# Four layer norms computed by chunks inside the stages that produce their input, and causal attention's high parts cast from PSUM

## The chip, the cores and the metric

The kernel runs on all 8 cores of one Trainium2 chip. Every core runs the same program over all 2048 tokens of 128 features for the first five blocks and keeps its own 256 rows at the end. The metric is the device time in microseconds (us) of the slowest core; it counts from the first to the last instruction and a little around them.

## The reference

The reference is a chain of eight residual blocks on x (1 x 2048 x 128, f32). Each block first takes a layer norm over the 128 features, without a gain; the feed-forward network (FFN) takes a second one inside, with gain and shift:

```
norm(x) = (x - mean) / sqrt(var + 1e-5)
x = x + linear_attention(norm(x))
x = x + ffn(norm(x))              # 0.5 * silu(h @ w1 + b1) @ w2 + its own input, h = gain * norm(input) + shift
x = x + delta_rule(norm(x))       # 64-row chunks, 4 heads, input + (alpha * o) @ Wr
x = x + ffn(norm(x))              # the same weights
x = x + causal_attention(norm(x)) # 16 heads of 8 features, 2048 x 2048 scores a head, softmax
x = x + experts(norm(x))          # router over 16 experts in 4 groups, 4 chosen, and a shared expert
x = x + bilinear_attention(norm(x))
x = x + experts(norm(x))
```

## The kernel before

Activations stay in SBUF as X (the stream), U (the norm's output) and UT (U turned, features on partitions), 16 tiles of 128 tokens, in NC = 4 chunks of TC = 4 tiles. The program is a row of stages. Each stage is one or more blocks; inside a block every engine has its own instruction list, written out by hand, with waits on semaphores, and a block ends when every engine has reached its end.

In front of every stage stands `layernorm` (from L67), a block of its own. VectorE takes `bn_stats` of the 16 tiles (L103), works out the variance in two groups of 8 tiles by seven small operations (L110 to L129) that stand between the statistics of the other group, GpSimd takes the inverse root by a power (L186, 8 columns at a time), VectorE normalises tile by tile into U (L134), TensorE turns each tile (L207) and ScalarE copies the four turned chunks to UT (L201). For the FFN (`inner`) there follow a second variance, a second root (L189) and a scaling on ScalarE (L197), and VectorE copies to UT with gain and shift (L155). The same block issues the loads of the following stage's weights on SP (L92).

The FFN (`ffn`, from L491) runs over the chunks: TensorE's `up(c + 1)`, four products of 512 columns (L534), stands ahead of `down(c)`, 16 products of 128 columns (L543); ScalarE applies silu (L560); VectorE prepares X + U + bias (L570, L572) and adds the result to X (L576). All 128-column f32 products make two TensorE records each, transposes one.

The delta rule's last part ("dro", L1448 to L1481) and causal attention's projection (`project`, L1253) do the same for their output: turn, copy on ScalarE, product, add to X on VectorE (L1481, L1298).

Causal attention's preparation ("cap", L842 to L942) projects to queries, keys and values (L884), adds the bias (L926), turns the result (L891) in twelve groups of four transposes, and ScalarE copies each group to `flat` (L906), spread over the columns. Queries and keys are then split into three bf16 parts: ScalarE casts all 2048 columns to the high part (L911), VectorE takes the rest (L938), casts it to the middle part (L940) and takes the low part (L942). SP copies the parts by 24 DMAs (L833) to the rows that the score products read (`stack`). The block's end waits until they have landed (L861). The next block, `quads`, computes the scores and the softmax.

## Time and profile before

| | |
|---|---|
| Median of 3 runs | 1536.61 us (1535.32 to 1589.27) |
| Profiled execution's own time | 1526.74 us |
| Its span (core 1, the slowest of 8: 1508.0 to 1524.6 us) | 1524.6 us |
| PE busy | 1226.1 us (80%) |
| DVE busy | 1019.1 us (67%) |
| ACT busy | 624.9 us (41%) |
| POOL busy | 363.4 us (24%) |

PE is TensorE, DVE VectorE, ACT ScalarE, POOL GpSimd, SP the engine that issues DMAs; PEld is TensorE's load of stationary operands, "PEq", "SPq" an engine's instruction queue. In core 1 the stages around the change lie at 190 to 236 us (first FFN and the norm behind it), 454 to 481 us (the delta rule's output and the norm behind it), 481 to 524 us (second FFN and norm), 524 to 565 us (causal attention's preparation) and 1036 to 1058 us (projection and norm). The busy shares are averages over stages with different limits, so each of these stretches has to be read by itself. "Granted clock" is the share of TensorE's full 2.4 GHz that it was given: 1.00 or 0.50 (1.2 GHz), or a mean between them over a window.

### The profile page before, as it was taken

Reading aid. Unit: us, or ns where it says so; the run is one execution under the profiler, and the core shown is the slowest. Engines: PE = TensorE matmul, PEld = TensorE weight load, DVE = VectorE, ACT = ScalarE, POOL = GpSimd, SP = SyncE. Lnnn points to the kernel's source line nnn. Section 1 sums busy time; section 2 is a strip of 40 time slices with the busy share of each in tenths; the row PEclk is TensorE's granted clock in tenths of the full one; section 3 lists DMA queues with packets and bytes.
Section 4 is the critical chain, followed back from the end, with each engine's and each line's share of the span. In section 5 each row is a group of like instructions: output and inputs, shape, how many; then the busy total and the mean of one; then the engine's idle time right before and its main releaser. Section 6 shows DMA issues by size and latency. Waiting matters only on the chain. (4 is left out here: it accounts for less than half of the span.)

```text
span 1524.6 us, 28747 instructions; the slowest of 8 cores (1508.0 to 1524.6 us)
## 1 busy us (share of the span) xinstructions
PE 1226.1 (80%) x11134; PEld 665.0 (44%) x11134; DVE 1019.1 (67%) x2309; ACT 624.9 (41%) x1228; POOL 363.4 (24%) x292
## 2 busy tenths in 40 slices
PE   3686386999976756898888888886797798999984
PEld 1232155998864521222222222224575353455553
DVE  3899636778744556799878896515864674777743
ACT  1111234010113142568777777762673003354433
POOL 1756405312101200010112001011001370244440
PEclk8999585999967965799999999985898899999996
DMA  4000100000000021000100200003000110000001
GB/s 128 0 0 0 30 6 11 4 4 4 4 2 1 20 41 40 4 1 1 25 19 2 43 2 1 1 1 115 1 1 15 35 35 0 2 1 2 2 1 43
DMA packets 14487, 24.58 MB, mean 16 GB/s; under 512 B 5328, under 2 KB 9360, under 8 KB 13840
## 3 DMA queue, kind: packets, MB, share of 16 engines
q1 hardware_dynamic: 14352, 22.75, 5.7%
q8 instruction: 89, 1.46, 0.4%
q14 instruction: 46, 0.38, 0.1%
HBM read 16.22 MB, written 0.13 MB: 11 GB/s over the span
## 5 line engine op out<-in xcount | busy, mean ns | idle before, releaser
L1166 ACT ACTIVATE caq_pt<-caq_s 128x512 f32<-128x512 f32 (+3 forms) x640 | 298.1, 540 | 94.1 <-PE caq_s L1104 47.6
L1241 DVE TENSOR_REDUCE caq_most<-caq_s 128x1 f32<-128x512 f32 x384 | 236.8, 681 | 54.3 <-PE caq_s L1091 53.7
L1104 PE MATMUL caq_s<-ca_qs,ca_ks 49*128 49x512 bf16 (+3 forms) x640 | 182.7, 367 | 58.3 <-ACT caq_pt L1166 43.8
L1091 PE MATMUL caq_s<-ca_ks,ca_qs 48*128 48x512 bf16 (+3 forms) x640 | 181.6, 378 | 17.8 <-PEq L40 10.8
L1129 PE MATMUL caq_pv<-caq_pt,ca_vh 128*32 128x512 f32 (+3 forms) x1280 | 163.2, 585 | 0.0
L1104 PEld LDWEIGHTS caq_s<-ca_qs,ca_ks 49*128 49x128 bf16 x640 | 49.0, 95 | 229.8 <-ACT caq_pt L1166 191.8
L1238 DVE CUSTOM_DVE_ANT_0 caq_seen<-caq_s,ca_later 128x128 f32<-128x128 f32 (+3 forms) x256 | 112.3, 487 | 52.2 <-PE caq_s L1091 51.4
L1211 POOL TENSOR_TENSOR caq_rden<-caq_fin,caq_minus 128x16 f32<-128x16 f32 x16 | 46.4, 2903 | 414.1 <-ACT caq_fin L1186 414.1
L2112 POOL TENSOR_TENSOR ahead_room<-ahead_room 128x512 f32<-128x512 f32 x56 | 77.6, 1385 | 141.6 <-ACT ahead_room L2091 141.6
L2120 DVE TENSOR_REDUCE bas_most<-bas_s 128x2 f32<-128x1024 f32 x64 | 77.7, 1222 | 39.4 <-PE bas_s L1975 39.4
L2091 ACT ACTIVATE ahead_room<-bas_s 128x1024 f32<-128x1024 f32 x64 | 65.5, 1024 | 89.0 <-PE bas_s L1993 89.0
L1091 PEld LDWEIGHTS caq_s<-ca_ks,ca_qs 48*128 48x128 bf16 x640 | 48.7, 96 | 58.2 <-DVE caq_most L1241 31.8
L1989 PE MATMUL bas_s<-ba_qT,ba_kT 64*128 64x256 f32 x512 | 68.8, 388 | 2.6 <-ACT ahead_room L2091 1.2
L2016 PE MATMUL bas_pv<-ahead_room,ba_v 128*64 128x256 f32 x512 | 69.0, 390 | 0.1
L456 POOL TENSOR_TENSOR la_sq<-la_st,la_phi 128x512 f32<-128x512 f32 x36 | 55.1, 1537 | 42.5 <-DVE la_st L386 40.8
L275 PE MATMUL la_acc<-la_sq,la_pick 128*128 128x512 f32 x72 | 43.1, 694 | 22.4 <-POOL la_sq L456 22.4
L1989 PEld LDWEIGHTS bas_s<-ba_qT,ba_kT 64*128 64x128 f32 x512 | 45.6, 187 | 13.8 <-ACT ahead_room L2091 6.2
L1903 POOL TENSOR_TENSOR ba_kT<-bak_by_cos,bak_by_sin 128x512 f32<-128x512 f32 x32 | 40.5, 1268 | 38.2 <-DVE bak_by_sin L1883 38.2
L1572 PE MATMUL drr_bank<-drr_AT,drr_ma 64*64 64x64 f32 x1280 | 49.2, 219 | 0.0
L1572 PE MATMUL drr_bank<-drr_A,drr_mt 64*64 64x64 f32 x1280 | 47.1, 221 | 2.6 <-POOL drr_AT L1545 1.8
L655 PE MATMUL m_z<-m_down,m_hT 128*128 128x128 f32 x360 | 46.2, 278 | 2.1 <-issue 2.1
L655 PEld LDWEIGHTS m_z<-m_down,m_hT 128*128 128x128 f32 x360 | 43.8, 194 | 5.5 <-issue 5.5
(401 smaller groups left out, 2300.2 us busy)
## 6 DMA issues: line engine op xcount, KB each, us to landing
bak_w<-in_ba_w SPq DMA_DIRECT2D x8, 320.0 KB
...
```

The lines of the kernel that those rows point to most:

```text
L655: mm = nc.tensor.matmul(z[c % 2][:, i, :], hT[c % 2][:, b, i * P:(i + 1) * P], down[:, b, :], start=(b == 0), stop=(b == NB - 1))
L1091: nc.tensor.matmul(ring(("maxima", m))[:, 0:width], qs[q % 2][rows(h, ROWS), h // 2, i * P:(i + 1) * P], ks[q % 2][rows(h, ROWS), h // 2, ...
L1104: mm = nc.tensor.matmul(s2[j % WRING][:, lo:CH], ks[q % 2][rows(h, ROWS + 1), h // 2, k * P:(k + 1) * P], qs[q % 2][rows(h, ROWS + 1), h / ...
L1129: mm = nc.tensor.matmul(pv[h * VW:(h + 1) * VW, lo:CH], vh[q % 2][:, k, h, :], pt[n % SLOTS][:, h, lo:CH], start=k == 0, stop=n == last_ce ...
L1166: nc.scalar.activation(pt[n % SLOTS][:, h, lo:CH], s2[j % WRING][:, lo:CH], ACT.Exp, scale=scale).then_inc(S("exp"), 1)
L1238: nc.vector.tensor_tensor_reduce(seen[n % 2][:, 0:width], ring(("maxima", m))[:, 0:width], later[:, CH - width:CH], 1.0, -3e38, ALU.add, A ...
L1241: nc.vector.tensor_reduce(dst, ring(("maxima", m))[:, 0:width], AX.X, ALU.max).then_inc(S("freed"), 1)
L1572: mm = nc.tensor.matmul(dst[rows(q), h, :], still[rows(q), h, :], moving[rows(q), h, :], start=True, stop=True)
L1989: nc.tensor.matmul(s2[:, h, k, :], kT[head(h), p, (KT * m + k) * P:(KT * m + k + 1) * P], qT[head(h), p, :], start=k == 0, stop=False)
L2016: mm = nc.tensor.matmul(pv[p % 2][head(h), 0:OWN], v[:, KT * m + k, p, head(h)], pt[n % SLOTS][:, h, k, :], start=m == 0 and k == 0, stop= ...
L2112: pool.tensor_tensor(total, pt[(n - 1) % SLOTS][:, :, 0, :] if m == 1 else total, pt[n % SLOTS][:, :, 0, :], ALU.add).then_inc(S("acc"), 1)
L2120: nc.vector.tensor_reduce(most[p % 2][:, t, c, :], scores(j), AX.X, ALU.max).then_inc(S("most"), 1)
```

## The change

A class `Norm` holds the norm's steps for one chunk of four tiles. Four of the norms lose their block and are done by chunks in the block that writes X: the one before the delta rule in the first FFN, the one before causal attention in the second FFN, the one before the second FFN (with its inner norm) in "dro", and the one before the first experts in `project`. The roots take four columns at a time. Before a chunk's norm VectorE finishes the statistics and variance of the next chunk. The loads of the following weights are issued at the start of the FFN blocks and of `project`.

In causal attention's preparation the high parts of queries and keys are cast by ScalarE straight from the turned PSUM banks, and VectorE takes the rest from the same banks, group by group, with a buffer each for queries and keys (U serves for the keys); the low part of the queries goes to GpSimd. The six groups of stacking DMAs have a new order, and TensorE waits for them at its first score product instead of at the block's end.

```diff
+    def statistics(self, dve, c):
+        for i in range(TC * c, TC * (c + 1)):
+            self.nc.vector.bn_stats(self.stats[:, i, :], self.G["X"][:, i, :]).then_inc(self("stats"), 1)
+    def variance(self, dve, c):
+        tt, ts, stt = self.nc.vector.tensor_tensor, self.nc.vector.tensor_scalar, self.nc.vector.scalar_tensor_tensor
+        s = slice(TC * c, TC * (c + 1))
+        dve.wait_ge(self("stats"), TC * (c + 1))
+        tt(self.mdiff[:, s], self.stats[:, s, 1], self.stats[:, s, 4], ALU.subtract).then_inc(self("mdiff"), 1)
+        tt(self.msum[:, s], self.stats[:, s, 1], self.stats[:, s, 4], ALU.add).then_inc(self("msum"), 1)
+        tt(self.squares[:, s], self.stats[:, s, 2], self.stats[:, s, 5], ALU.add).then_inc(self("squares"), 1)
+        dve.wait_ge(self("mdiff"), c + 1)
+        stt(out=self.spread[:, s], in0=self.mdiff[:, s], scalar=0.25, in1=self.mdiff[:, s],
+            op0=ALU.mult, op1=ALU.mult).then_inc(self("spread"), 1)
+        dve.wait_ge(self("msum"), c + 1)
+        ts(self.mean[:, s], self.msum[:, s], 0.5, None, ALU.mult).then_inc(self("mean"), 1)
+        dve.wait_ge(self("squares"), c + 1)
+        dve.wait_ge(self("spread"), c + 1)
+        stt(out=self.var[:, s], in0=self.squares[:, s], scalar=1.0 / P, in1=self.spread[:, s],
+            op0=ALU.mult, op1=ALU.add).then_inc(self("var"), 1)
+        dve.wait_ge(self("var"), c + 1)
+        ts(self.ve[:, s], self.var[:, s], LN_EPS, None, ALU.add).then_inc(self("ve"), 1)
+    def root(self, pool, c):
+        s = slice(TC * c, TC * (c + 1))
+        pool.wait_ge(self("ve"), c + 1)
+        pool.tensor_tensor(self.rstd[:, s], self.ve[:, s], self.G["mhalf"][:, 0:TC], ALU.pow).then_inc(self("rstd"), 1)
+    def normalise(self, dve, c):
+        dve.wait_ge(self("mean"), c + 1)
+        dve.wait_ge(self("rstd"), c + 1)
+        for i in range(TC * c, TC * (c + 1)):
+            self.nc.vector.tensor_scalar(self.G["U"][:, i, :], self.G["X"][:, i, :], self.mean[:, i:i + 1], self.rstd[:, i:i + 1],
+                                         ALU.subtract, ALU.mult).then_inc(self("u"), 1)
...
+    def inner_norm(self, act, c):
+        act.wait_ge(self("rstd2"), c + 1)
+        act.wait_ge(self("u"), TC * (c + 1))
+        for i in range(TC * c, TC * (c + 1)):
+            self.nc.scalar.activation(self.H[:, i, :], self.G["U"][:, i, :], ACT.Copy,
+                                      scale=self.rstd2[:, i:i + 1]).then_inc(self("h"), 1)
+    def turn(self, pe, c, bank):
+        pe.wait_ge(self("h" if self.inner else "u"), TC * (c + 1))
+        for i in range(TC):
+            mm = self.nc.tensor.transpose(bank[:, i * P:(i + 1) * P], self.H[:, TC * c + i, :], self.G["ident"][:, :])
+        mm.then_inc(self("turned"), 1)
+    def scaled_features(self, dve, c, bank):
+        dve.wait_ge(self("turned"), c + 1)
+        self.nc.vector.tensor_scalar(self.G["UT"][:, bass.ts(c, CH)], bank[:, :], self.gain, self.shift, ALU.mult,
+                                     ALU.add if self.shift is not None else ALU.bypass).then_inc(self("ut"), 1)
+    def features(self, act, c, bank):
+        act.wait_ge(self("turned"), c + 1)
+        self.nc.scalar.activation(self.G["UT"][:, bass.ts(c, CH)], bank[:, :], ACT.Copy).then_inc(self("ut"), 1)
...
-        layernorm(nc, G, name + "ln", [], True, G["ffn_gain"][:, 0:1], G["ffn_shift"][:, 0:1], quantised if dequantise else None)
         if dequantise:
+            layernorm(nc, G, name + "ln", [], True, G["ffn_gain"][:, 0:1], G["ffn_shift"][:, 0:1], quantised)
             with nc.Block() as block:
...
+        after = Norm(nc, G, S, "after", False)
+        turned = [S.ps(f"turned{n}", [P, CH]) for n in range(2)]
         with nc.Block() as block:
+            @block.sync
+            def _(sp):
+                for dst, src in loads:
+                    sp.dma_start(dst, src).then_inc(S("loaded"), 16)
+                sp.wait_ge(S("loaded"), 16 * len(loads))
...
                     mm.then_inc(S("z"), 1)
 
+                def turn(c):
+                    if c >= 2:
+                        pe.wait_ge(after("ut"), c - 1)
+                    after.turn(pe, c, turned[c % 2])
                 up(0)
                 for c in range(NC):
                     if c + 1 < NC:
                         up(c + 1)
                     down(c)
+                    if c:
+                        turn(c - 1)
+                turn(NC - 1)
...
+                    if c >= 2:
+                        after.features(act, c - 2, turned[c % 2])
+                for c in range(NC - 2, NC):
+                    after.features(act, c, turned[c % 2])
+            @block.gpsimd
+            def _(pool):
+                for c in range(NC):
+                    after.root(pool, c)
...
+                    dve.wait_ge(S("x"), c + 1)
+                    after.statistics(dve, c)
+                    after.variance(dve, c)
+                    if c:
+                        after.normalise(dve, c - 1)
+                after.normalise(dve, NC - 1)
...
+        if not weights:
+            weights = ExpertWeights(S, W)
+            layernorm(nc, G, name + "ln", weights.loads, False, ahead=weights.matrices)
+        up, down, gate, bias, tri, trig = weights.up, weights.down, weights.gate, weights.bias, weights.tri, weights.trig
...
-            left = y[:, :, :].rearrange("p i f -> p (i f)")
+            left = [x[:, :, :].rearrange("p i f -> p (i f)") for x in (y, G["U"])]
+            spread = lambda x, n: x.rearrange("r (p j) -> r j p", j=NT)[:, 4 * (n % 4):4 * (n % 4) + 4, :]
...
-                    for s, g, name in ((0, 0, "high"), (0, 1, "middle"), (1, 2, "high"), (0, 2, "low"), (1, 1, "middle"), (1, 0, "low")):
-                        sp.wait_ge(R(name), s + 1)
-                        stack(sp, 0, s, g, R("rows"))
-                    sp.wait_ge(R("rows"), 16 * (4 + 2 * PARTS * HEADS))
+                    sp.wait_ge(R("rows"), 16 * 4)
+                    for s, g, name, value in ((0, 0, "high", 4), (0, 1, "middle", 1), (1, 2, "high", 8), (1, 1, "middle", 2),
+                                              (0, 2, "low0", 1), (1, 0, "low1", 1)):
+                        sp.wait_ge(R(name), value)
+                        stack(sp, 0, s, g, S("first_stack"))
...
+                    pool.wait_ge(R("middle"), 1)
+                    pool.tensor_tensor(parts[:, 0, 2, :], left[0], parts[:, 0, 1, :], ALU.subtract).then_inc(R("low0"), 1)
...
-                        nc.scalar.activation(flat[:, n // 4, :].rearrange("r (p j) -> r j p", j=NT)[:, 4 * (n % 4):4 * (n % 4) + 4, :],
-                                             turned[n % 4][:, :, :], ACT.Copy).then_inc(R("flat"), 1)
-                    def high(s):
-                        act.wait_ge(R("flat"), 4 * (s + 1))
-                        nc.scalar.activation(parts[:, s, 0, :], flat[:, s, :], ACT.Copy).then_inc(R("high"), 1)
-                    for s in range(3):
-                        for n in range(4 * s, 4 * s + 4):
-                            flattened(n)
-                        if s < 2:
-                            high(s)
+                        nc.scalar.activation(spread(flat, n), turned[n % 4][:, :, :], ACT.Copy).then_inc(R("flat"), 1)
+                    def high(n):
+                        act.wait_ge(R("turned"), n + 1)
+                        nc.scalar.activation(spread(parts[:, n // 4, 0, :], n), turned[n % 4][:, :, :], ACT.Copy).then_inc(R("high"), 1)
+                    for n in range(8):
+                        high(n)
+                    for n in range(8, 12):
+                        flattened(n)
...
-                        dve.wait_ge(R("high"), s + 1)
-                        if s:
-                            dve.wait_ge(R("low"), s)
-                        nc.vector.tensor_tensor(left[:, :], flat[:, s, :], parts[:, s, 0, :], ALU.subtract).then_inc(R("left"), 1)
-                        dve.wait_ge(R("left"), s + 1)
-                        nc.vector.tensor_copy(parts[:, s, 1, :], left[:, :]).then_inc(R("middle"), 1)
-                        dve.wait_ge(R("middle"), s + 1)
-                        nc.vector.tensor_tensor(parts[:, s, 2, :], left[:, :], parts[:, s, 1, :], ALU.subtract).then_inc(R("low"), 1)
-        quads(nc, G, stack, qs, ks, vh, vall, later, pick, block_mask, y, SCALE)
-        project(nc, G, y, wproj, bproj)
+                        for n in range(4 * s, 4 * s + 4):
+                            dve.wait_ge(R("high"), n + 1)
+                            nc.vector.tensor_tensor(spread(left[s], n), turned[n % 4][:, :, :], spread(parts[:, s, 0, :], n),
+                                                    ALU.subtract).then_inc(R("left"), 1)
+                        dve.wait_ge(R("left"), 4 * (s + 1))
+                        nc.vector.tensor_copy(parts[:, s, 1, :], left[s]).then_inc(R("middle"), 1)
+                    dve.wait_ge(R("middle"), 2)
+                    nc.vector.tensor_tensor(parts[:, 1, 2, :], left[1], parts[:, 1, 1, :], ALU.subtract).then_inc(R("low1"), 1)
...
+                    if m == 0:
+                        pe.wait_ge(first_stack, 16 * 2 * PARTS * HEADS)
...
+def project(nc, G, y, wproj, bproj, weights):
...
+        after = Norm(nc, G, R, "after", False)
+        features = [R.ps(f"features{n}", [P, CH]) for n in range(NC)]
         with nc.Block() as block:
+            @block.sync
+            def _(sp):
+                for dst, src in weights.loads:
+                    sp.dma_start(dst, src).then_inc(R("loaded"), 16)
+                weights.matrices(sp)
+                sp.wait_ge(R("loaded"), 16 * len(weights.loads))
...
+                for c in range(NC):
+                    after.turn(pe, c, features[c])
...
+            after = Norm(nc, G, R, "after", True, G["ffn_gain"][:, 0:1], G["ffn_shift"][:, 0:1])
+            features = [R.ps(f"features{n}", [P, CH]) for n in range(NC)]
...
+                    for c in range(NC):
+                        after.turn(pe, c, features[c])
...
+                    for c in range(NC):
+                        after.inner_norm(act, c)
...
+                        after.statistics(dve, c)
+                        after.variance(dve, c)
+                        if c:
+                            after.normalise(dve, c - 1)
+                            after.second_variance(dve, c - 1)
+                    after.normalise(dve, NC - 1)
+                    after.second_variance(dve, NC - 1)
+                    for c in range(NC):
+                        after.scaled_features(dve, c, features[c])
...
-        ffn(nc, G, W, "f1", True)
-        delta_rule(nc, G, W)
-        ffn(nc, G, W, "f2", False)
-        causal_attention(nc, G, W)
+        with Stage(nc, "dw") as D:
+            weights = DeltaWeights(D, W)
+            ffn(nc, G, W, "f1", True, weights.loads)
+            delta_rule(nc, G, weights)
         with Stage(nc, "ahead") as A:
             ahead = Ahead(A, W)
-            experts(nc, G, W, "m1", ahead)
+            with Stage(nc, "ew") as E:
+                experts_weights = ExpertWeights(E, W)
+                with Stage(nc, "cw") as C:
+                    weights = CausalWeights(C, W)
+                    ffn(nc, G, W, "f2", False, weights.loads)
+                    causal_attention(nc, G, W, weights, experts_weights)
+                experts(nc, G, W, "m1", experts_weights, ahead)
```

The order in the first FFN on TensorE; f_hid is `up`, f_z is `down`, drln_turned and f_turned are the norm's transposes. Before:

```order
L534 MATMUL f_hid<-UT,w 128x512 x8
L543 MATMUL f_z<-w,f_y 128x128 x16
L534 MATMUL f_hid<-UT,w 128x512 x4
L543 MATMUL f_z<-w,f_y 128x128 x16
L534 MATMUL f_hid<-UT,w 128x512 x4
L543 MATMUL f_z<-w,f_y 128x128 x32
L527 UNCONDITIONAL_BRANCH
L203 UNCONDITIONAL_BRANCH
L207 MATMUL drln_turned<-ident,U 128x128 x16
L88 UNCONDITIONAL_BRANCH
L1375 UNCONDITIONAL_BRANCH
L1382 MATMUL drp_ps<-dr_ww,UT 128x128 x16
```

Now:

```order
L634 MATMUL f_hid<-UT,w 128x512 x8
L643 MATMUL f_z<-w,f_y 128x128 x16
L634 MATMUL f_hid<-UT,w 128x512 x4
L643 MATMUL f_z<-w,f_y 128x128 x16
L570 MATMUL f_turned<-ident,U 128x128 x4
L634 MATMUL f_hid<-UT,w 128x512 x4
L643 MATMUL f_z<-w,f_y 128x128 x16
L570 MATMUL f_turned<-ident,U 128x128 x4
L643 MATMUL f_z<-w,f_y 128x128 x16
L570 MATMUL f_turned<-ident,U 128x128 x8
L621 UNCONDITIONAL_BRANCH
L1555 UNCONDITIONAL_BRANCH
L1562 MATMUL drp_ps<-dw_ww,UT 128x128 x16
```

The transposes of chunks 0 and 1 stand between two chunks of the FFN's own products, those of 2 and 3 at the end; the 16 of the separate norm are gone.

The order in the same block on VectorE, from one chunk's add to X to the next chunk. Before:

```order
L576 SCALAR_TENSOR_TENSOR X<-f_z,f_xub 128x512
L570 TENSOR_TENSOR f_xu<-X,U 128x512
L572 TENSOR_TENSOR f_xub<-f_xu,hb 128x512
L576 SCALAR_TENSOR_TENSOR X<-f_z,f_xub 128x512
L570 TENSOR_TENSOR f_xu<-X,U 128x512
L572 TENSOR_TENSOR f_xub<-f_xu,hb 128x512
```

Now (f_after_... are the norm's small tiles, U its output):

```order
L693 SCALAR_TENSOR_TENSOR X<-f_z,f_xub 128x512
L513 BN_STATS f_after_stats<-X 128x6 x4
L519 TENSOR_TENSOR f_after_mdiff<-f_after_stats 128x4
L520 TENSOR_TENSOR f_after_msum<-f_after_stats 128x4
L521 TENSOR_TENSOR f_after_squares<-f_after_stats 128x4
L523 SCALAR_TENSOR_TENSOR f_after_spread<-f_after_mdiff 128x4
L526 TENSOR_SCALAR f_after_mean<-f_after_msum 128x4
L529 SCALAR_TENSOR_TENSOR f_after_var<-f_after_squares,f_after_spread 128x4
L532 TENSOR_SCALAR f_after_ve<-f_after_var 128x4
L543 TENSOR_SCALAR U<-X,f_after_mean,f_after_rstd 128x128 x4
L687 TENSOR_TENSOR f_xu<-X,U 128x512
L689 TENSOR_TENSOR f_xub<-f_xu,hb 128x512
```

Between the add to X of chunk c and the preparation of chunk c + 1 there are now the statistics and seven small operations of chunk c, and then the normalisation of chunk c - 1, for which the transposes wait.

The order on ScalarE in causal attention's preparation. Before:

```order
L906 ACTIVATE cap_flat<-cap_turned 128x4x128 x4
L911 ACTIVATE ca_parts<-cap_flat 128x2048
L906 ACTIVATE cap_flat<-cap_turned 128x4x128 x4
L911 ACTIVATE ca_parts<-cap_flat 128x2048
L906 ACTIVATE cap_flat<-cap_turned 128x4x128 x4
L920 ACTIVATE ca_vall<-cap_turned 128x512 x4
```

Now:

```order
L621 UNCONDITIONAL_BRANCH
L1046 UNCONDITIONAL_BRANCH
L1054 ACTIVATE ca_parts<-cap_turned 128x4x128 x8
L1050 ACTIVATE cap_flat<-cap_turned 128x4x128 x4
L1062 ACTIVATE ca_vall<-cap_turned 128x512 x4
```

The two casts of 2048 columns are gone, and eight of the twelve copies from the turned banks are now the casts.

## Rows read from the trace of the kernel before

**Rows 1.** The page, part 5: a group's operation, busy us, mean ns.
```profile
L456 POOL TENSOR_TENSOR la_sq<-la_st,la_phi 128x512 f32<-128x512 f32 x36 | 55.1, 1537 | 42.5 <-DVE la_st L386 40.8
```

**Rows 2.** Timeline, first FFN, core 1: start us, us, engine, line, operation, idle before.
```profile
208.60 3.73 PE L543 MATMUL f_z<-w,f_y 128*128 128x128 f32 x32
212.17 3.60 PE L534 MATMUL f_hid<-UT,w 128*128 128x512 f32 x8
212.45 0.69 DVE L576 SCALAR_TENSOR_TENSOR X<-f_z,f_xub 128x512 f32<-128x512 f32 x1 [4.99 <-PE f_z L543]
215.61 7.31 PE L543 MATMUL f_z<-w,f_y 128*128 128x128 f32 x64
```

**Rows 3.** The same timeline, the norm behind the first FFN and the next stage.
```profile
224.49 1.65 DVE L103 BATCH_NORM_STATS2 drln_stats<-X 128x6 f32<-128x128 f32 x8 [0.77 <-PEq L40]
228.39 0.17 DVE L110 TENSOR_TENSOR drln_msum<-drln_stats 128x8 f32<-128x8 f32 x1
229.16 0.17 DVE L129 TENSOR_SCALAR drln_ve<-drln_var 128x8 f32<-128x8 f32 x1
229.79 4.19 DVE L134 TENSOR_SCALAR U<-X,drln_mean,drln_rstd 128x128 f32<-128x128 f32 x16 [0.46 <-POOL drln_rstd L186]
234.54 0.60 ACT L201 ACTIVATE UT<-drln_turned 128x512 f32<-128x512 f32 x1 [0.43 <-PE drln_turned L207]
235.93 3.75 PE L1382 MATMUL drp_ps<-dr_ww,UT 128*128 128x128 f32 x16 [1.43 <-PEq L40]
```

**Rows 4.** Instructions of line L186, the inverse roots on GpSimd: ns min/median/max.
```profile
L186 POOL TENSOR_TENSOR m1ln_rstd<-m1ln_ve,mhalf x2: 1635/1664/1693, 1049.9 to 1051.5; 128x8 f32<-128x8 f32 x2
L186 POOL TENSOR_TENSOR m2ln_rstd<-m2ln_ve,mhalf x1: 706/706/706, 1491.3 to 1491.3; 128x2 f32<-128x2 f32 x1
```

**Rows 5.** Timeline of TensorE in linear attention, around a wait for GpSimd.
```profile
68.27 1.13 PE L275 MATMUL la_acc<-la_sq,la_pick 128*128 128x512 f32 x2 [1.33 <-POOL la_sq L456]
71.58 2.08 PE L275 MATMUL la_acc<-la_sq,la_pick 128*128 128x512 f32 x2 [2.19 <-POOL la_sq L456]
```

**Rows 6.** Windows: busy us of each engine (x instructions), granted clock, DMA share, GB/s.
```profile
223.00:226.00 3.00, 0.00 (x0) 0.00 (x0) 2.21 (x9) 0.00 (x0) 0.00 (x0) 0.84 0.10 25
466.00:470.00 4.00, 0.00 (x0) 0.00 (x0) 3.86 (x26) 0.00 (x0) 1.22 (x1) 0.67 0.01 2
484.00:486.00 2.00, 2.00 (x5) 0.83 (x4) 0.00 (x0) 1.24 (x2) 0.00 (x0) 0.89 0.00 0
```

**Rows 7.** Delta rule's output by tile (ns, first and last start), then the timeline.
```profile
L1481 DVE TENSOR_TENSOR X<-dro_z,dro_xu x4: 691/692/692, 458.5 to 463.1; 128x512 f32<-128x512 f32 x4
473.66 4.90 ACT L197 ACTIVATE f2ln_H<-U,f2ln_rstd 128x128 f32<-128x128 f32 x16 [11.84 <-POOL f2ln_rstd L189]
480.78 8.93 PE L534 MATMUL f_hid<-UT,w 128*128 128x512 f32 x16 [1.69 <-PEq L40]
```

**Rows 8.** Timeline, causal attention's projection and the first router.
```profile
1040.44 0.69 DVE L1298 TENSOR_TENSOR X<-cao_z,cao_xb 128x512 f32<-128x512 f32 x1 [1.67 <-PE cao_z L1279]
1057.91 1.86 PE L662 MATMUL m_logits<-m_gate,UT 128*128 128x16 f32 x8 [1.58 <-PEq L40]
```

**Rows 9.** Timeline, second FFN's end to causal attention's first scores; last, a wait of SP.
```profile
510.97 0.69 DVE L576 SCALAR_TENSOR_TENSOR X<-f_z,f_xub 128x512 f32<-128x512 f32 x1 [1.55 <-PE f_z L543]
523.71 10.56 PE L884 MATMUL cap_proj<-ca_wqkv,UT 128*128 128x384 f32 x32 [1.43 <-PEq L40]
539.29 1.91 ACT L911 ACTIVATE ca_parts<-cap_flat 128x2048 bf16<-128x2048 f32 x1
541.23 7.55 SPq L833 DMA_DIRECT2D ca_qs<-ca_parts  x8
554.21 6.60 SPq L833 DMA_DIRECT2D ca_ks<-ca_parts  x8
564.90 0.40 PE L1091 MATMUL caq_s<-ca_ks,ca_qs 48*128 48x128 bf16 x4 [10.76 <-PEq L40]
SPq L844 <- DMA ca_ks<-ca_parts: 3.1, 1, 3.1
```

143 lines of the change are left out of this document (101 added, 42 removed).

## The prediction

> **What bounds the kernel now.** I first read the page's busy shares: TensorE 80%, VectorE 67%, an average that decides nothing. What counts is each stretch that the change touches, so I read the timeline of core 1 there. In the FFN [rows 2] `up` (8 records in 3.60 us) starts at 212.17, just as `down` of 208.60 (3.73 us) is ending, and the next `down` follows it at once: TensorE is never idle, while VectorE sat idle for 4.99 us before its add. The FFN is bound by TensorE, and any wait put between its products lengthens it. Behind it [rows 3] the order turns around: VectorE runs statistics, small operations and normalisation from 224.49 on, TensorE has only transposes, and the next stage's products start at 235.93. Here the chain is add, statistics, variance, root, normalise, turn, copy, block boundary. In causal attention's preparation [rows 9] SP is the one: its 24 DMAs are issued one after another from 541.23 to 554.21 + 6.60 = 560.81, then it waits 3.1 us for their landing, and the scores start at 564.90.
>
> **The FFN's tail (gain).** The last `down` ends at 215.61 + 7.31 = 222.92 [rows 2]; the delta rule's products start at 235.93 [rows 3], 13.0 us later. Now from the end of that `down`: 0.12 us to VectorE (208.60 + 3.73 to 212.45 [rows 2]), add 0.69, four statistics 0.83 (1.65 / 2), seven small operations 0.94 (228.39 to 229.16 + 0.17) [rows 3], a root of four columns, four normalisations 1.05 (4.19 / 4), four transposes at the slow clock 0.94 (4 x 3.75 / 16; a transpose makes one record), a copy 0.60, a boundary 0.79 (234.54 + 0.60 to 235.93) [rows 3]. The root takes 1.66 us for 8 columns and 0.71 for 2 [rows 4]; on the line between them 4 columns take 1.02, with those two as bounds. With 0.08 us for each of seven hand-overs the sum is 7.6 us. The normalisation of chunk 2 (1.05) lies beside the root. The gain is 5.4 us. Behind the second FFN the same chain stands against 523.71 - 510.87 = 12.8 us (the last add starts 0.1 behind `down`) [rows 9], a gain of 5.2. **-10.6 us** for both.
>
> **The FFN's middle (loss).** On TensorE the transposes of chunk c - 1 stand behind `down(c)` and ahead of `up(c + 2)`. They wait for the normalisation of c - 1, and VectorE does that after the add, statistics and variance of chunk c, which need `down(c)`. So TensorE finishes `down(c)` and stands: 0.12 + 0.69 + 0.83 + 0.94 + 1.05 and three hand-overs, 3.8 us. Behind TensorE's wait are queued `up(c + 2)` and `down(c + 1)`, for which silu on ScalarE waits in turn. The four transposes themselves take 0.46 us (4 x 7.31 / 64) [rows 2]. This happens behind `down(1)` and `down(2)` of each FFN, four times: 4 x 4.27 = **+17.1 us**. The bounds are narrow, since each piece is a row: 3.4 to 4.2 us a wait.
>
> **TensorE's clock in those waits.** No FFN row shows such a wait, so its price is bounded. In linear attention two products took 1.13 us before a wait of 2.19 us and 2.08 us behind it [rows 5]: the clock fell in a shorter gap than 3.8. Behind the first FFN it fell about 2.1 us after the last product (granted 0.84 over 223 to 226) [rows 6]. But behind the delta rule's output, where the last add started at 463.1 [rows 7], a window without any product still shows 0.67 from 466 to 470 [rows 6], a fall some 4 us late. Once fallen, the first 16 records of the second FFN took 8.93 us from 480.78 [rows 7], against 2 x 3.60 at full clock [rows 2]: 1.7 us lost, and the granted 0.89 over 484 to 486 [rows 6] puts the rise at 484.4, 3.7 us in, so 1.8 lost. I take 1.8 and 0.5 for transposes at the slow clock, four times: **+9.2 us**. The bounds are 0 (the clock stays) and 4.1 each (it needs twice as long; 3.75 us of products from 235.93 passed without any rise [rows 3]).
> The Trainium skill, "TensorE: Matmul & The Clock Gate", section "HAM oscillation - how this bites in real kernels", describes loops whose matmul bursts are parted by waits: the clock is lost in every iteration, and the warm-up paid each time instead of once. By that rule the sum has all four prices; without it the sum would be 9.2 us lower. Rows 5 speak for it, the late fall in rows 6 against it.
> Causal attention's projection now starts 7.6 us after the last product instead of directly behind sixteen transposes. Before it ran at full clock (0.33 us a record, 10.56 / 32) [rows 9]. I charge one more warm-up, **+1.8 us** (0 to 3.6). The delta rule's first products were at the slow clock already.
>
> **Delta rule's output and the norm behind it.** VectorE becomes the bound from the first add at 458.5 [rows 7]. A chunk costs 0.69 + 0.83 + 0.94 + 1.05, three dependent small operations of the second variance 0.5 and hand-overs 0.1, together 4.1 us, the first 2.5 (no normalisation yet). That gives 458.5 + 2.5 + 3 x 4.1 = 473.3. Then the last chunk: 1.05 + 0.5, root 1.02, four scalings 1.22 (4.90 / 16 x 4) [rows 7], transposes 0.94, a VectorE copy 0.81 (a PSUM operation of 512 columns; estimate from the 0.69 add), boundary 0.8 and hand-overs 0.6: 480.3 against 480.78. **-0.5 us** (bounds -2 and +2): what the removed block saved, the doubled number of small operations takes.
>
> **Projection and the first router.** The same way: 1040.44 + 2.5 + 3 x 3.6 = 1053.7, then 1.05 + 0.94 + 0.60 + 0.9 + 0.4 = 1057.6, against 1057.91 [rows 8]. **-0.3 us** (-1.5 to +2). The weights' loads cost nothing in either version: SP issues them beside VectorE's work, and nothing waits for SP there.
>
> **Causal attention's preparation.** The first stacking DMA left at 541.23, as the cast of 1.91 us ended [rows 9]. Four direct casts take the place of the four copies, so SP starts 1.9 us earlier. The 24 issues remain and are continuous; SP stays the bound. VectorE's parts and the queries' low part on GpSimd hide behind it: on GpSimd 2048 columns take at most 4 x 1.54 = 6.2 us [rows 1], and SP asks for them 16 DMAs (about 13 us) after its start. The block boundary (560.81 + 3.1 = 563.9 to 564.90, 1.0 us) now runs beside the landing: 0.9 more. **-2.8 us**; bounds -4.5 and, if the spread bf16 casts are slow, 0.
>
> **Sum**: 17.1 + 9.2 + 1.8 - 10.6 - 0.5 - 0.3 - 2.8 = **+13.9 us** on the profiled execution's 1526.7, that is 1540.6. The median of the runs lies 9.9 us above that execution, at 1536.6; the forecast for it is 1550.5 us.
>
> **Rivals.**
> Clock kept (20%): the waits are there, but the clock holds. For it: the late fall in rows 6. Against: rows 5. It gives 13.9 - 9.2 - 1.8 = +2.9, 1539.5 us.
> Faster (12%): the transposes' wait costs nothing, as if the normalisation of chunk c - 1 were over before TensorE ends `down(c)`. VectorE's 4.99 us of idle time a chunk would hold it. The point from which it decides is the order on VectorE: the normalisation would have to stand before the add of chunk c; the listed order puts it behind. Then 4 x 0.46 - 10.6 - 3.6 = -12.4, 1524.2 us.
> Clock slow to return (12%): each of the five warm-ups costs another 1.8, +22.9, 1559.5 us. The cold products from 235.93 speak for it, the second FFN's start against it.
> The small parts don't do what they say (6%): slow spread casts eat the earlier DMAs, and the two VectorE-bound joints gain nothing: +3.6 on the forecast, +17.5, 1554.1 us.
>
> **How the numbers follow.** The forecast has 50%. The range 1534 to 1560 takes in it and all rivals but the faster one, with some room for the bounds of the middle terms. Within 2% of 1536.6 means 1505.9 to 1567.3, about what a measurement of this kernel can tell from no change. The faster rival ends inside that; beyond it on the fast side I leave 1%, on the slow side, slow warm-ups with the upper bounds of the other terms, 4%.
>
> **What would show it.** In the changed kernel's FFNs, TensorE idle for 3.8 us before the transposes behind `down(1)` and `down(2)`, released by VectorE's normalisation, and the granted clock at 0.50 for 3 to 4 us behind each; each FFN from its first product to the end of the last `down` about 13 us longer; then 7.6 us to the next stage. VectorE without gaps between the adds in "dro" and the projection. SP's first stack 1.9 us earlier against the projection's end. The prediction is wrong if TensorE has no idle time before those transposes, or if the FFN's products keep their pace behind it.

## The result, and the profile after

The changed kernel is slower, by less than 2%: ratio to the kernel before 1.0121 (95% interval 1.0086 to 1.0156), and 1.0159 (1.0141 to 1.0178) when it was run once more beside the experiments. On the 1536.6 us shown before that is 1555.2 us; the profiled execution took 1553.46 us (span 1551.6, core 0; 1540.5 to 1551.6 over the cores). The median of its five runs, 1572.13 us, is no measure of it: in three of the five the cores of a die ran at a lower clock. The forecast was 1550.5 us.

The second ratio is the one that the stages bear out. Between the second profiles of both kernels (`before_again`, `after_again`) the median span of the cores grew from 1518.0 to 1542.1 us, by 24.1; 1.0159 is 24.4 us, 1.0121 only 18.6. The three runs of before that the first ratio rests on took 1535.3 to 1539.0 us, its profiled execution 1526.7, and the medians of before beside the experiments are 1527.4 to 1532.4 us.

The table gives stages as medians over the eight cores, worked out from the traces' first and last instructions; "again" is the second profile of the changed kernel. The FFNs count from first to last product, "tail" from there to the next stage's first product. The first experts count from the router's first product to the next stage's first load, and bilinear attention from there to the first load of the last stage.

| stage, us | before | after | again | forecast change |
|---|---|---|---|---|
| first FFN | 31.2 | 44.2 | 44.1 | +13.2 |
| tail | 13.0 | 7.7 | 7.5 | -5.4 |
| dro and the norm behind | 26.9 | 26.9 | 27.0 | -0.5 |
| second FFN | 30.1 | 43.6 | 43.3 | +13.2 |
| tail | 12.9 | 7.8 | 7.8 | -5.2 |
| causal projection | 10.6 | 12.7 | 12.8 | +1.8 |
| to the first scores | 30.5 | 34.7 | 34.6 | -2.8 |
| cao and the norm behind | 21.5 | 21.6 | 21.6 | -0.3 |
| first experts | 110.3 | 111.1 | 111.0 | 0 |
| bilinear attention | 321.6 | 327.1 | 323.3 | 0 |

**The FFN's middle.** The timeline of core 0 in the first FFN, around the first and the second wait of TensorE, then windows (busy us of PE, PEld, DVE, ACT and POOL, granted clock, DMA share, GB/s):

```profile
214.63 0.69 DVE L693 SCALAR_TENSOR_TENSOR X<-f_z,f_xub 128x512 f32<-128x512 f32 x1 [4.64 <-PE f_z L643]
217.04 1.12 DVE L543 TENSOR_SCALAR U<-X,f_after_mean,f_after_rstd 128x128 f32<-128x128 f32 x4
218.22 1.12 PE L570 MATMUL f_turned<-ident,U 128*128 128x128 f32 x4 [3.69 <-DVE U L543]
219.13 6.17 PE L634 MATMUL f_hid<-UT,w 128*128 128x512 f32 x8
225.14 3.73 PE L643 MATMUL f_z<-w,f_y 128*128 128x128 f32 x32
...
232.55 1.12 PE L570 MATMUL f_turned<-ident,U 128*128 128x128 f32 x4 [3.68 <-DVE U L543]
233.46 5.88 PE L643 MATMUL f_z<-w,f_y 128*128 128x128 f32 x32
```

```profile
219.00:222.00 3.00, 3.00 (x6) 1.45 (x5) 0.49 (x1) 1.28 (x2) 0.00 (x0) 0.50 0.03 5
222.00:226.00 4.00, 4.00 (x13) 1.97 (x13) 0.00 (x0) 2.04 (x3) 0.00 (x0) 0.71 0.00 0
```

Where `up` followed `down` at once in [rows 2], TensorE now stands for 3.69 us, and what released it is the normalisation that ended at 217.04 + 1.12. Behind it the eight records of `up` take 6.17 us instead of 3.60: the granted clock is 0.50 (1.2 GHz) from 219 to 222. The second wait is the same, with `down(3)` at 5.88 instead of 3.73 us.

Core 0 is one of eight. Each FFN has two waits, so two profiles of eight cores show 64 of them; all last 3.7 us, and behind 60 the products run slower. Behind four the clock holds, as here in the second FFN of core 0 in `after_again`:

```profile
506.15 0.66 PE L570 MATMUL f_turned<-ident,U 128*128 128x128 f32 x4 [3.69 <-DVE U L543]
506.65 3.60 PE L634 MATMUL f_hid<-UT,w 128*128 128x512 f32 x8
```

In that second profile the products behind a wait take 1.75 us more in the mean. In 11 of its 29 waits with a loss the four transposes still run at full clock (0.65 or 0.66 us instead of 1.12), and the clock falls behind them.

**The tail** of the same FFN, and the next stage's first products:

```profile
239.45 0.69 DVE L693 SCALAR_TENSOR_TENSOR X<-f_z,f_xub 128x512 f32<-128x512 f32 x1 [5.62 <-PE f_z L643]
242.02 1.04 POOL L537 TENSOR_TENSOR f_after_rstd<-f_after_ve,mhalf 128x4 f32<-128x4 f32 x1 [9.43 <-DVE f_after_ve L532]
243.18 1.11 DVE L543 TENSOR_SCALAR U<-X,f_after_mean,f_after_rstd 128x128 f32<-128x128 f32 x4 [0.20 <-POOL f_after_rstd L537]
244.44 1.09 PE L570 MATMUL f_turned<-ident,U 128*128 128x128 f32 x4 [0.23 <-DVE U L543]
245.56 0.60 ACT L580 ACTIVATE UT<-f_turned 128x512 f32<-128x512 f32 x1 [0.72 <-PE f_turned L570]
247.01 3.75 PE L1562 MATMUL drp_ps<-dw_ww,UT 128*128 128x128 f32 x16 [1.49 <-PEq L40]
```

`down` ended at 233.46 + 5.88 = 239.34, the next products start at 247.01: 7.7 us, where [rows 2, 3] had 13.0. The root of four columns takes 1.04 us (estimated 1.02 between [rows 4]).

**Causal attention's preparation.** The timeline from the first transposes to the first scores:

```profile
554.40 1.97 PE L1035 MATMUL cap_turned<-ident,cap_xq 128*128 128x128 f32 x16 [0.65 <-DVE cap_xq L1068]
555.10 17.78 ACT L1054 ACTIVATE ca_parts<-cap_turned 128x512 bf16<-128x512 f32 x8 [14.79 <-PE cap_turned L1035]
564.13 7.39 SPq L973 DMA_DIRECT2D ca_qs<-ca_parts  x8
572.90 5.63 SPq L973 DMA_DIRECT2D ca_ks<-ca_parts  x8
578.58 2.67 SPq L973 DMA_DIRECT2D ca_qs<-ca_parts  x4
581.29 3.91 SPq L973 DMA_DIRECT2D ca_ks<-ca_parts  x4
588.24 0.40 PE L1235 MATMUL caq_s<-ca_ks,ca_qs 48*128 48x128 bf16 x4 [8.47 <-DMA ca_ks<-ca_parts]
```

and one wait of SP there (us in total, times, longest):

```profile
SPq L973 <- ACT ca_parts L1054: 1.4, 1, 1.4
```

One cast takes 17.78 / 8 = 2.22 us. Four of them lie ahead of the first stack, which leaves 9.7 us after the first transpose (6.3 before, median of the cores in both); then SP waits another 1.4 us for the keys' casts. The last stack's issue begins 29.5 us after the first transpose against 25.0: +4.5. From there to the scores 4.5 us against 4.9, since the block's boundary lies beside the landing: -0.4. Together the +4.1 of the table.

**The two joints bound by VectorE.** Last add and first product behind "dro", then behind the projection ([rows 7, 8] before):

```profile
477.58 0.68 DVE L1675 TENSOR_TENSOR X<-dro_z,dro_xu 128x512 f32<-128x512 f32 x1
489.40 9.36 PE L634 MATMUL f_hid<-UT,w 128*128 128x512 f32 x16 [2.77 <-PEq L40]
```

```profile
1066.77 0.69 DVE L1460 TENSOR_TENSOR X<-cao_z,cao_xb 128x512 f32<-128x512 f32 x1
1075.26 1.86 PE L796 MATMUL m_logits<-ew_gate,UT 128*128 128x16 f32 x8 [2.48 <-PEq L40]
```

Behind "dro" the last add now comes 11.8 us ahead of the next products instead of 17.7, but it comes later itself; the table's sums barely move.

### The profile page after: what moved, and what is told of

It is laid out like the page before. It is cut to its first block and busy times, and to the rows that moved or that the text cites. A ratio compares the mean times of both kernels' runs of the same rounds, so it can differ in the third digit from the quotient of the medians.

```text
span 1551.6 us, 28723 instructions; the slowest of 8 cores (1540.5 to 1551.6 us)
## 1 busy us (share of the span) xinstructions
PE 1235.6 (80%) x11134; PEld 672.2 (43%) x11134; DVE 1031.6 (66%) x2376; ACT 631.0 (41%) x1226; POOL 372.0 (24%) x303
## 5 line engine op out<-in xcount | busy, mean ns | idle before, releaser
L1273 PE MATMUL caq_pv<-caq_pt,ca_vh 128*32 128x512 f32 (+3 forms) x1280 | 159.1, 571 | 0.0
L1382 DVE CUSTOM_DVE_ANT_0 caq_seen<-caq_s,cw_later 128x128 f32<-128x128 f32 (+3 forms) x256 | 112.3, 489 | 45.5 <-PE caq_s L1235 44.5
L275 PE MATMUL la_acc<-la_sq,la_pick 128*128 128x512 f32 x72 | 43.6, 703 | 18.6 <-POOL la_sq L456 18.6
L693 DVE SCALAR_TENSOR_TENSOR X<-f_z,f_xub 128x512 f32<-128x512 f32 x8 | 5.5, 692 | 60.9 <-PE f_z L643 60.9
L2084 DVE TENSOR_TENSOR bak_by_cos<-bak_plain,ahead_room 128x512 f32<-128x512 f32 (+1 forms) x40 | 25.4, 636 | 29.3 <-PE bak_swapped L2051 27.1
```

What stands on the lines that cost most here:

```text
L1273: mm = nc.tensor.matmul(pv[h * VW:(h + 1) * VW, lo:CH], vh[q % 2][:, k, h, :], pt[n % SLOTS][:, h, lo:CH], start=k == 0, stop=n == last_ce ...
L1382: nc.vector.tensor_tensor_reduce(seen[n % 2][:, 0:width], ring(("maxima", m))[:, 0:width], later[:, CH - width:CH], 1.0, -3e38, ALU.add, A ...
```

## The experiments

Each is built on the changed kernel; ratios are to the kernel before on the same chip. The expectations of experiments 2 to 4 took 1.0121 as the changed kernel's ratio; read against 1.0159 they would have been 0.004 higher.

**1. The kernel before again** (`before_again`), for bilinear attention.

> The kernel before once more, for its trace. The changed kernel's bilinear attention took 327.1 us (median of the cores) against 321.6 before, though nothing in it was changed; its projections ran at a granted clock of 0.81 to 0.91 where six of the eight cores before had 1.00. Theory A, chance: whether a core's dense products get 0.81 or 1.00 varies from execution to execution; this run shows a number of cores at 0.81 other than two, and a bilinear attention between 321.6 and 328. Theory B, the change brings it: bilinear attention takes 321.6 within 0.5 us again, with six or more cores at 1.00. Time ratio to before 1.000.

Ratio 1.000 (0.9985 to 1.0015); bilinear attention 321.75 us, no core at 0.81. (The expectation counts two cores of before as slower in this stage. Its first profile has cores 6 and 7 at 0.81 only between 52 and 211 us, and no core at 0.81 in bilinear attention.) The changed kernel's second profile (`after_again`) settles the other half.

> The changed kernel once more, for a second trace beside those of the same chip. Theory: the clock of 0.81 in its FFNs and in bilinear attention was that one execution's; without it bilinear attention takes 323.3 us as in the three kernels derived from it (which leaves 1.6 us above the kernel before), and the FFNs 43 us each instead of 44.2 and 43.6. Ratio to before 1.012. Rival: bilinear attention stays at 327 us.

Ratio 1.0159, where 1.012 was expected; bilinear attention 323.3 us. Windows of core 0 in bilinear attention's projections, the changed kernel first, its second run below:

```profile
1240.00:1250.00 10.00, 10.00 (x23) 4.89 (x22) 5.82 (x10) 0.38 (x1) 6.13 (x6) 0.81 0.12 34
```

```profile
1240.00:1250.00 10.00, 10.00 (x28) 5.13 (x28) 7.35 (x14) 0.38 (x1) 7.15 (x7) 1.00 0.11 33
```

TensorE is busy throughout in both, with 23 records at 0.81 and 28 at 1.00. In the first profile the four cores with 30 us at 0.81 in this stage took 327.8 to 328.7 us, the four with 16 to 18 us took 325.8 to 326.4, and without any the second took 323.1 to 323.5. So the 3.8 us between the two profiles are that execution's clock, not the change. The remaining 1.7 us (and 0.7 in the first experts) stand in all ten kernels derived from the changed one and in neither profile of before: they are the change's. They go with TensorE's clock too: at 0.50 for 36 us of this stage in the changed kernel's second profile and its ten derivatives (medians 35.5 to 36.1), for 29 us before (29.2 and 29.6). The FFNs, though, were not faster without the 0.81: 44.1 and 43.3 us, where 43 was expected of both.

**2. Transposes last** (`turns_last`). ScalarE's copies to UT move behind its last silu with them, here and in experiment 7.

```diff
                     down(c)
-                    if c:
-                        turn(c - 1)
-                turn(NC - 1)
+                for c in range(NC):
+                    turn(c)
```

> The changed kernel with the four groups of transposes behind the last down of each FFN, so that TensorE waits for no normalisation between its products. Theory A (the forecast's: the FFN's 12.9 and 13.4 us are two waits of 3.7 us each, the transposes' 0.46 each and the slow clock behind the waits): both FFNs return to 31.2 and 30.1 us from first to last product, the tails stay at 7.7 us, since the transposes of chunks 0 to 2 lie beside the last add and norm; 26 us less than the changed kernel, a ratio to before of 0.995. Rival B: the products are slowed by the other work that now stands beside them (GpSimd's roots, VectorE's norm, the loads), not by the wait; then the FFNs stay above 36 us each and the ratio above 1.002. Rival C: the transposes pile up behind the last down; then the tails grow to 9 us or more and the ratio is 0.997.

Ratio 1.0036 (1.0018 to 1.0054), a miss: 0.995 or 0.997 was expected. Of the 0.007 to 0.009, 0.004 is the base of 1.0121; causal attention's scores and softmax, which no edit touches, took 4.6 us longer than in `after_again`. The stages in question came out clearly. FFNs 31.2 and 30.5 us: the 13 us each are gone with the waits, though the roots, the norm and the loads still stand beside the products; rival B falls. The tails are 9.0 and 9.1 us, as rival C had it, but not for its reason. VectorE in the first FFN:

```profile
219.06 0.69 DVE L690 SCALAR_TENSOR_TENSOR X<-f_z,f_xub 128x512 f32<-128x512 f32 x1 [2.17 <-PE f_z L643]
221.46 1.12 DVE L543 TENSOR_SCALAR U<-X,f_after_mean,f_after_rstd 128x128 f32<-128x128 f32 x4
222.49 0.69 DVE L684 TENSOR_TENSOR f_xu<-X,U 128x512 f32<-128x512 f32 x1
223.21 0.69 DVE L686 TENSOR_TENSOR f_xub<-f_xu,hb 128x512 f32<-128x512 f32 x1
223.94 0.69 DVE L690 SCALAR_TENSOR_TENSOR X<-f_z,f_xub 128x512 f32<-128x512 f32 x1
```

The last add follows without a gap: VectorE is late. `down` has ended at 222.5, and the residual's two operations still stand ahead of the add. TensorE's wait had hidden that.

**3. The wait kept, the clock kept up** (`warm_wait`).

```diff
+                    if c < NC - 1:
+                        for b in range(FB):
+                            nc.tensor.matmul(turned[c % 2][:, :], w1[:, b * P:(b + 1) * P], UT[:, bass.ts(NC - 1, CH)], start=True, stop=True)
                     after.turn(pe, c, turned[c % 2])
```

> The changed kernel with four products of 512 columns (results thrown away, 3.6 us at full clock) in front of the transposes of chunks 0 to 2 in each FFN, so that TensorE computes while it would wait. Theory A (the slow clock behind a wait costs 2.3 us each and more): up behind the transposes takes 3.6 us instead of 6.2, and an FFN takes 31.2 + 2 x (3.7 + 0.5) = 39.6 us instead of 44, 9 us less for both; ratio to before 1.006. Rival B, the clock costs nothing and the products are slowed otherwise: 44 us or more each, ratio 1.012 or above.

```profile
214.49 3.60 PE L652 MATMUL f_turned<-UT,w 128*128 128x512 f32 x8
218.33 0.66 PE L570 MATMUL f_turned<-ident,U 128*128 128x128 f32 x4 [0.25 <-DVE U L543]
218.83 3.60 PE L634 MATMUL f_hid<-UT,w 128*128 128x512 f32 x8
```

Ratio 1.0101 (1.0079 to 1.0123); FFNs 39.1 and 39.2 us (39.6 expected). With the wait filled, `up` takes 3.60 us again. That is the split: of the 13 us by which an FFN grows, 8 and 9 are the waits and the transposes, and 5 and 4 the slow clock behind them. Against 1.0159 the ratio is 0.0058 lower, 8.9 us, where the two FFNs gained 9.1; against 1.0121 it would be only 3 us.

**4. The old preparation** (`cap_as_before`): the old order of the groups too, VectorE's subtractions over 2048 columns, the queries' low part back on VectorE, and the wait at the block's end. Only ScalarE's part of the edit is shown.

```diff
-                    for n in range(8):
-                        high(n)
-                    for n in range(8, 12):
-                        flattened(n)
+                    for s in range(3):
+                        for n in range(4 * s, 4 * s + 4):
+                            flattened(n)
+                        if s < 2:
+                            high(s)     # one cast of 2048 columns
```

> The changed kernel with causal attention's preparation as it was: f32 copies of the turned groups and one cast of 2048 columns each (the rest is taken in place, so that the buffers fit), the six groups in their old order, and the wait for them at the block's end. Theory A (the eight casts into spread bf16 at 2.2 us each make the preparation 4.1 us longer and not 2.8 shorter): from the projection's end to the first scores 30.5 us instead of 34.7, ratio to before 1.009. Rival B, the slow clock behind the shorter norm makes the preparation longer: it stays at 34 us or more, ratio 1.012. What remains then is the projection's 2.1 us.

To the first scores 30.9 us, SP's start 6.3 us after the first transpose. Rival B falls: the projection is as slow as in the changed kernel (12.8 us), and the preparation nearly as fast as before. The ratio, 1.0137 (1.0103 to 1.0170), is a miss: 1.009 was expected. Against 1.0159 it is 3.4 us less, where the stage gained 3.7, but the two intervals overlap. The stage is settled by its eight cores (30.8 to 31.2 us), not by the ratio.

**5. The FFNs' norms in blocks again** (`ffn_blocks`).

```diff
-            ffn(nc, G, W, "f1", True, weights.loads)
+            ffn(nc, G, W, "f1", True, [])
+            layernorm(nc, G, "drln", weights.loads, False)
```

and the same behind the second.

> The changed kernel with the norms behind both FFNs in blocks of their own again; the norms inside the delta rule's output and the projection, the preparation's casts and the loads stay changed. Theory A: FFNs and what lies behind them as before (31.2, 13.0, 30.1, 12.9, projection 10.6 us); what remains is the preparation's 4.1, less 0.3 twice, a longer dro and cao of 0.3 and 0.5, and 2.3 us in the first experts and bilinear attention: 6 to 7 us, ratio 1.004. Rival B, the preparation is slow only behind the shorter norm (slow clock): then it is back near 30.5 us and the ratio is 1.001.

Ratio 1.0040 (1.0020 to 1.0059). FFNs 30.8 and 30.7, tails 13.0 and 13.2, projection 10.6: as before. To the first scores 34.6 us, behind a projection at full clock. The casts alone do it.

**6. Contiguous casts** (`high_unspread`). Here the high parts hold the tokens in another order than the middle and low parts. The kernel leaves out the step that would bring them together, so it does not compute the reference's attention, and only its times count.

```diff
+            high_part = lambda n: parts[:, n // 4, 0, CH * (n % 4):CH * (n % 4 + 1)].rearrange("r (j p) -> r j p", j=TC)
-  nc.scalar.activation(spread(parts[:, n // 4, 0, :], n), turned[n % 4][:, :, :], ACT.Copy)
+  nc.scalar.activation(high_part(n), turned[n % 4][:, :, :], ACT.Copy)
```

> The changed kernel with the eight high casts written to contiguous columns (the high parts then hold the tokens in another order, VectorE reads them back the same way; the rest is unchanged). It asks whether the 2.2 us are the cast to bf16 or the writing of single bf16 values 32 bytes apart. Theory A, the spread: a cast takes 0.6 to 0.9 us, SP's first stack comes 4 to 5 us sooner, from the projection's end to the first scores 28 to 29 us instead of 34.7 (the forecast was 27.7), ratio 1.008. Theory B, the cast from PSUM itself: 2.2 us and 34.6 us remain.

```profile
553.14 7.41 SPq L973 DMA_DIRECT2D ca_qs<-ca_parts  x8
553.39 0.60 ACT L1055 ACTIVATE ca_parts<-cap_turned 128x512 bf16<-128x512 f32 x1 [0.34 <-PE cap_turned L1036]
560.59 5.63 SPq L973 DMA_DIRECT2D ca_ks<-ca_parts  x8
```

A cast takes 0.60 us, and SP goes from the first group to the next without waiting (553.14 + 7.41 = 560.55). To the first scores 26.4 us, better than forecast for the change; ratio 1.0088 (1.0068 to 1.0108). The cast to bf16 costs nothing here: the f32 copies of 512 contiguous columns (`ca_vall`) take 0.60 us too. Writing single values apart costs 1.6 us of the 2.2.

**7. Two downs behind, residual ahead** (`lag2`).

```diff
                     down(c)
-                    if c:
-                        turn(c - 1)
+                    if c >= 2:
+                        turn(c - 2)
+                turn(NC - 2)
                 turn(NC - 1)
...
+                skip(0)
                 for c in range(NC):
+                    if c + 1 < NC:
+                        skip(c + 1)
```

`skip(c)` holds the two operations xu and xub of chunk c.

> The changed kernel with the transposes of a chunk two downs behind it instead of one (chunk 0 behind down(2), chunk 1 behind down(3)), and VectorE's preparation of the residual one chunk ahead of the add that needs it. With all transposes last the FFNs were back to 31.2 and 30.5 us but the tails grew to 9.0 us, because xu and xub of the last chunk stood behind a normalisation on VectorE, 1.3 us late. Theory: FFNs 31.7 and 31.0 us (31.2 and 30.5 with 0.5 us for a group of transposes between products), tails 7.7 us, projection 12.7 us, ratio 1.002, 1 to 2 us below the kernel with all transposes last. Rival: TensorE still waits for the normalisation of chunk 0 or 1; then an FFN takes 33 us or more.

```profile
216.77 0.60 PE L570 MATMUL f_turned<-ident,U 128*128 128x128 f32 x4
217.21 3.74 PE L643 MATMUL f_z<-w,f_y 128*128 128x128 f32 x32
221.05 0.69 DVE L698 SCALAR_TENSOR_TENSOR X<-f_z,f_xub 128x512 f32<-128x512 f32 x1 [0.49 <-PE f_z L643]
```

Ratio 0.9986 (0.9971 to 1.0001), lower than the 1.002 expected, though the stages came out as forecast: FFNs 31.7 and 31.0, tails 7.7 and 7.8 us. The transposes have no idle time ahead of them, and the last add waits for `down` again, not the other way round. This is the change with the FFNs' cost removed: 17 parts in a thousand below the changed kernel run on the same chip, and no slower than the kernel before.

**8. Runs of four** (`lag2_runs4`).

```diff
-  nc.scalar.activation(spread(parts[:, n // 4, 0, :], n), turned[n % 4][:, :, :], ACT.Copy)
+  nc.scalar.activation(spread(parts[:, n // 4, 0, :], n).rearrange("r j p -> r p j"),
+                       turned[n % 4][:, :, :].rearrange("r j p -> r p j"), ACT.Copy)
```

> The kernel lag2 with the eight high casts walking their 512 elements in another order: for each of 128 columns of a tile the four tiles one after another, so that four bf16 values lie side by side (8 bytes, then 24 bytes on) instead of one (2 bytes, then 30 bytes on); what is computed is the same. Casts to contiguous columns took 0.60 us, those to single values 2.22 us. Theory A, each separate small write costs: four side by side need a quarter of the writes and a cast takes 0.6 to 1.2 us; from the projection's end to the first scores 27 to 29 us, ratio 0.995. Theory B, the time goes by elements as long as they aren't all in one run: 2.2 us and 34.6 us stay, ratio 0.9986 as for lag2.

```profile
524.74 7.28 SPq L978 DMA_DIRECT2D ca_qs<-ca_parts  x8
525.07 0.60 ACT L1059 ACTIVATE ca_parts<-cap_turned 128x512 bf16<-128x512 f32 x1 [0.42 <-PE cap_turned L1040]
532.07 5.62 SPq L978 DMA_DIRECT2D ca_ks<-ca_parts  x8
547.46 0.39 PE L1241 MATMUL caq_s<-ca_ks,ca_qs 48*128 48x128 bf16 x4 [8.93 <-DMA ca_ks<-ca_parts]
```

The same values to the same places in another order: 0.60 us a cast instead of 2.22, as if contiguous, and 26.5 us to the first scores instead of 34.6. Ratio 0.9952 (0.9916 to 0.9988).

**9. f32 copies and casts on VectorE** (`lag2_prep`): ScalarE's part as in experiment 4, without `high`.

```diff
                     for s in range(2):
+                        dve.wait_ge(R("flat"), 4 * (s + 1))
+                        nc.vector.tensor_copy(parts[:, s, 0, :], flat[s]).then_inc(R("high"), 1)
```

> The kernel lag2 with the preparation's f32 copies as before, the high casts as one cast of 2048 columns on VectorE (1.23 us, as the middle one, against 1.91 us on ScalarE), and TensorE's wait for the stacked rows kept at its first score product. Theory: SP starts 0.7 us sooner than in the kernel before and the boundary's 0.9 us lie beside the landing: from the projection's end to the first scores 30.9 - 1.6 = 29.3 us instead of lag2's 34.6, ratio 0.9986 - 0.0035 = 0.995. Rival: VectorE becomes late with the keys' high cast, SP waits for it as it does in the changed kernel, and 31 us or more remain, ratio 0.9965.

To the first scores 28.8 us (29.3 expected), ratio 0.9963 (0.9931 to 0.9996). Behind the runs of four by 2.3 us of stage: the copies come first and the cast after them.

**10. A warm tail** (`lag2_warm_prep`, then `warm_runs4` with the runs of four). `warm(n)` issues n products of 512 columns whose results nobody reads.

```diff
+                warm(4)
                 turn(NC - 2)
                 turn(NC - 1)
```

> The kernel lag2_prep with four products of 512 columns (thrown away) behind each FFN's last down, ahead of the transposes of the last two chunks, so that TensorE's clock stays up until the next stage. Theory A (the projection's 1.7 to 2.2 us over the 10.6 before are the clock that falls in the tail): transposes 0.6 us instead of 1.1, tails 7.2 us instead of 7.7 as with warmed waits, projection 10.6 to 11 us instead of 12.3, the delta rule's first products faster too; 2 to 3 us less than lag2_prep, ratio 0.993. Rival B, the clock falls in the 1.4 us of copy and boundary all the same: projection 12 us or more, and the thrown-away products delay the transposes of chunk 2 by up to 0.5 us; ratio 0.995.

> The two that worked, in one kernel: lag2_runs4 (transposes two downs behind, high casts in runs of four bf16 values) with the four thrown-away products ahead of the last two groups of transposes in each FFN. Expected as the sum of the stages measured: FFNs 31.6 and 30.9 us, tails 7.2 and 7.3, projection 12.3, from the projection's end to the first scores 26.5; 2 to 3 us less than lag2_runs4, a ratio to before of 0.992 (0.989 to 0.995). Rival: the gains of lag2_warm_prep and lag2_runs4 over lag2 lay in the spread between runs; then the ratio is 0.996 or more.

TensorE in `warm_runs4`, first FFN's tail and the delta rule's first products, then the granted clock as causal attention's projection starts (at 508.93):

```profile
221.06 3.60 PE L650 MATMUL f_hid<-UT,w 128*128 128x512 f32 x8
224.56 0.63 PE L570 MATMUL f_turned<-ident,U 128*128 128x128 f32 x4
228.00 2.02 PE L1574 MATMUL drp_ps<-dw_ww,UT 128*128 128x128 f32 x16 [1.49 <-PEq L40]
```

```profile
505.00:508.90 3.90, 1.63 (x10) 0.84 (x9) 1.34 (x5) 1.19 (x2) 0.34 (x2) 1.00 0.00 0
509.00:511.00 2.00, 2.00 (x4) 1.13 (x5) 0.56 (x1) 0.00 (x0) 2.00 (x1) 0.54 0.04 12
```

Tails 7.2 and 7.3 us instead of 7.7 and 7.8. The delta rule's first 16 records take 2.02 us on five of the eight cores and 3.35 to 3.48 on three; in `lag2_runs4` no core was below 3.42. (In the two profiles of before four and three of the eight cores had 2.02; [rows 3] shows one of the others.) But the projection stays at 12.3 us: the clock held until 508.9 and fell as the products began. Theory A holds for the first tail, rival B for the second. Ratios 0.9930 (0.9898 to 0.9962) and 0.9940 (0.9918 to 0.9963). That `warm_runs4` beats the kernel before is shown; that the warm tail adds to `lag2_runs4` is not, since the intervals overlap.

## Why the prediction was right, and where it was wrong

The kernel became slower, by less than 2%, as forecast and by the mechanism named, and 1555.2 us lie in the range; but one term had the wrong sign. That the forecast lies as near as 4.7 us to that figure is partly luck: by the second ratio, which the stages bear out, it lay 10.5 us low.

- **The FFN's middle**, 26.3 us by the terms of waits and clock: 26.0 in the second profile (12.9 + 13.1). A wait took 3.7 us (3.8 said). Experiment 3 parts the sum into 17.0 us for waits and transposes (17.1 said) and 9.1 for the slow clock (9.2 said). Core 0 above lost 2.6 and 2.2 us behind its first two waits; the mean of the second profile is 1.75 (1.8 said, and 0.5 for the transposes at the slow clock). Experiments 2 and 3 show both parts as causes. The Trainium skill, "TensorE: Matmul & The Clock Gate", section "HAM oscillation - how this bites in real kernels", has each burst pay the warm-up. The traces agree for 60 of the 64 waits of the two profiles; behind four the clock held. As an account of the whole, the rival in which the clock holds is out.
- **The tails**, -10.6 us: -5.4 or -5.5 and -5.1. Right, with no link of the rows shown off by more than 0.15 us.
- **The cold projection**, +1.8: +2.1 and +2.2, gone in experiment 5. That the delta rule's first products "were at the slow clock already" was read from core 1 alone. In the two profiles of before seven of 16 cores ran them at full clock (2.02 us), in the changed kernel's none (3.65 to 3.76). That loss of 1.7 us on about half of the cores is missing from the sum.
- **Causal attention's preparation**, -2.8: +4.1. This is the step that failed. "Four direct casts take the place of the four copies" gave a cast of 512 columns into spread bf16 the price of the spread f32 copy, about 0.9 us; it took 2.22 (experiments 6 and 8 show that the way of writing is the cause). So SP did not start 1.9 us earlier but 3.4 later, and then waited for the keys' casts as well. The upper bound "if the spread bf16 casts are slow" was put at 0 without pricing it; it lay 4.1 too low. The rival of the small parts named the slow casts, with 6% and 3.6 us for all of its parts together; the casts alone missed by 6.9. The direction of the idea was sound: with casts of 0.60 us the stage is 4.1 us shorter than before.
- **The two joints**, -0.5 and -0.3: 0.0 or +0.1, and +0.1 to +0.2, within their bounds. The forecast left out that the first add of "dro" comes 0.3 us later behind the first transpose (4.9 us instead of 4.6).
- **Not in the sum**: 0.7 us in the first experts and 1.7 in bilinear attention. Of the first, the traces show the time between the last add and the next load 1.0 us longer, where the change has two more stages to close; of the second, 0.3 us at the first loads and some 1.0 us within the first 45 us of products. There 93 of the 96 cores of the changed kernel and its derivatives have a stretch at 0.50 about 42 us behind the stage's first load; before, four of 16 have it, and these took 322.1 to 322.5 us for the stage, the others 321.5 to 321.8. Neither was tested.

The misses add up to 6.9 (casts) + 1.0 (joints) + 2.4 us. By the two ratios the forecast lay 4.7 and 10.5 us low, so the sum of the named misses agrees with the second; but the other stages scatter by several us, so this is no proof that the list is complete. The attention's scores and softmax took 465.9 us on average over the 16 cores of before's two profiles and 469.1 over 76 cores of ten profiles of the changed kernel and its variants. The length follows the time that TensorE spent at 0.50 in the stage, 0.32 us for each us (correlation 0.94), 98 and 105 us on average: 2 of the 3 us. Whether the change moves the clock there, or ten profiles of changed kernels fell so by chance, is open. So is why the delta rule is 1 to 3 us shorter in every variant.
